# Two dense banks, norms in pieces, and another order of mixer, gathers and scatters in a macaron block on one core

### What is the reference?

```python
# x: (4, 1024, 128); 8 experts, top 2; w1 (8, 128, 256), w2 (8, 256, 128)
x = x + 0.5 * ffn(layernorm(x), router_w, w1, w2)
x = x + attn(layernorm(x), gate_W, value_W, gamma, beta)
x = x + 0.5 * ffn(layernorm(x), router_w, w1, w2)

def ffn(x, ...):
    topk_vals, topk_idx = top_k(tokens @ router_w.T, 2)
    weights = softmax(topk_vals)
    # all experts: gelu(tokens @ w1[e]) @ w2[e]; the two chosen ones are weighted and added

def attn(x, ...):                      # called the mixer below
    v = x @ value_W.T
    stacked = [v] + [roll(v, -s, axis=1) for s in (-32, -16, -4, -1, 1, 4, 16, 32)]
    gates = sigmoid(x @ gate_W.T)      # 9 x 128 columns
    out = sum(stacked * gates)
    return layernorm(out) * gamma + beta
```

### What was edited?

It does the following:

- ps_d gets two banks (ND = 2), ps_u three instead of four (NU = 3). `dense_down` and `down` wait for the reader of two products ago, not of the last.
- In the dense phase, `norm(2)` is cut into `norm_mean_var`, `inv_std` and `norm_rows`, each between two additions; choices and places move to later additions. Norm, choice and places of sequence 3, its router and its ranks leave the dense phase: norm(3) follows norm2(0), router(3) stands at (2, 2), its ranks at (2, 4).
- Sequence 0's mixer begins at (1, 9) instead of (1, 3), its units stand in blocks of 4, 4, 6 and 6, the last two in stretch 2, its transposed result at (2, 4). Sequence 1's units begin at (2, 7) instead of (2, 10).
- POOL gathers the results of stretch 1 ahead of the scatter of sequence 3, and those of stretch 2 ahead of the scatter of sequence 4.
- In stretches 2 to 6 routers and ranks stand at other pairs, and DVE's order has norms earlier among the gates; `combine_all(4)` comes behind `norm(7)`.
- Rows are loaded in 2 pieces instead of 4, those of stretch 2 at (1, 7). Results are stored once for two pairs.

```diff
-    CHUNKS = 4
+    CHUNKS = 2
-    NU, NTB, NY, NTH, NW = 4, 2, 4, 6, 4
+    NU, ND, NTB, NY, NTH, NW = 3, 2, 2, 4, 6, 4
-    ROUTED = {2: (4, 5, 8), 4: (5, 2, 4), 5: (6, 2, 4), 6: (7, 3, 5)}
+    ROUTER_AT = {(2, 2): 3, (2, 11): 4, (4, 2): 5, (5, 0): 6, (6, 0): 7}
+    RANK_AT = {(2, 4): 3, (3, 1): 4, (4, 4): 5, (5, 2): 6, (6, 2): 7}
-    UNITS_AT = {0: {(1, 3): 2, (1, 4): 3, (1, 5): 3, (1, 6): 3, (1, 7): 3, (1, 8): 3, (1, 9): 3}}
+    UNITS_AT = {0: {(1, 10): 4, (1, 11): 4, (2, 0): 6, (2, 1): 6}}
-    LOAD_AT = {(2, 1): 3, (3, 2): 4, (4, 9): 5, (5, 9): 6, (6, 9): 7}
+    LOAD_AT = {(1, 7): 2, (2, 8): 3, (3, 9): 4, (4, 9): 5, (5, 9): 6, (6, 9): 7}
-    MOVES = [("to", 1), ("to", 2), ("to", 3), ("from", 1), ("to", 4), ("from", 2)]
+    MOVES = [("to", 1), ("to", 2), ("from", 1), ("to", 3), ("from", 2), ("to", 4)]
...
-                sp.wait_ge(s_yread, G + 1)
-                t = tiles_of(G)
-                sp.dma_start(ys_tiles[n % 2][:, 2 * q:2 * q + t, :], y[:, G % NY, 0:t, :]).then_inc(s_ystore[G % NY], 16)
+                sp.wait_ge(s_yread, G + 2)
+                t, r = 2 + tiles_of(G + 1), G % NY // 2
+                sp.dma_start(ys_tiles[n % 2][:, 2 * q:2 * q + t, :], y_tiles[:, 4 * r:4 * r + t, :]).then_inc(s_ystore[r], 16)
...
-                    store_y(pair_of(n, q))
+                    if q % 2:
+                        store_y(pair_of(n, q - 1))
...
-                if G:
-                    pe.wait_ge(s_yread, G)
+                if G >= ND:
+                    pe.wait_ge(s_yread, G - ND + 1)
...
-                if i:
-                    pe.wait_ge(s_dread, i)
-                else:
+                if i >= ND:
+                    pe.wait_ge(s_dread, i - ND + 1)
+                elif i == 0:
                     pe.wait_ge(s_w, 16 * FH)
...
+            def norm_mean_var(n):
                 if n < BATCH:
-                    dve.wait_ge(s_x[b], 16)
-                norm_stats(0, x_seq(b), LN_EPS)
+                    dve.wait_ge(s_x[seq_of(n)], 16)
+                mean_var(0, x_seq(seq_of(n)))
+
+            def norm_rows(n):
...
                 dense_add(i)
-                if i == 3:
-                    norm(2)
+                if i == 4:
+                    norm_mean_var(2)
+                if i == 5:
+                    inv_std(0, LN_EPS)
                 if i == 6:
+                    norm_rows(2)
...
             norm2(0)
-            for u in range(1, U):
+            norm(3)
+            for u in range(1, 7):
                 gate(0, u)
+            choose(3)
+            for u in range(7, U):
+                gate(0, u)
+
+            combine_all(1)
+            places(3)
+            norm2(1)
             out_stats(0)
             out_add(0)
```

More of the change, by code:

```diff
@@ L187, in macaron_program @@
         s_down, s_yread = sem("down_done"), sem("y_copied")
-        s_ystore = [sem(f"y_stored_{r}") for r in range(NY)]
+        s_ystore = [sem(f"y_stored_{r}") for r in range(NY // 2)]
         s_xg = [[sem(f"rows_in_{k}_{c}") for c in range(CHUNKS)] for k in range(2)]
@@ L218, in turn_uses @@
                         keys += [("norm2", NORM2_AT[n, q], k) for k in range(2)]
-                    if n in ROUTED and q == ROUTED[n][1]:
-                        keys += [("route", ROUTED[n][0], k) for k in range(2)]
+                    if (n, q) in ROUTER_AT:
+                        keys += [("route", ROUTER_AT[n, q], k) for k in range(2)]
             return {key: i for i, key in enumerate(keys)}
@@ L485, in _ @@
                         turn_norm2(NORM2_AT[n, q])
-                    if n in ROUTED and q == ROUTED[n][1]:
-                        turn_norm(ROUTED[n][0])
-                        router(ROUTED[n][0])
+                    if (n, q) in ROUTER_AT:
+                        turn_norm(ROUTER_AT[n, q])
+                        router(ROUTER_AT[n, q])
                     s, units = units_at(n, q)
@@ L491, in _ @@
                         mix_unit(s, i)
-                    if n in ROUTED and q == ROUTED[n][2]:
-                        rank(ROUTED[n][0])
+                    if (n, q) in RANK_AT:
+                        rank(RANK_AT[n, q])
                 down(pair_of(n, PAIRS - 1))
@@ L732, in dense_add @@
                     xt = x_res[:, half * HT + j, :]
-                    t = dve.scalar_tensor_tensor(xt, ps_d[:, j * D:(j + 1) * D], w_all[:, 0, e, half * HT + j:half * HT + j + 1],
+                    t = dve.scalar_tensor_tensor(xt, ps_d[:, i % ND, j * D:(j + 1) * D], w_all[:, 0, e, half * HT + j:half * HT + j + 1],
                                                  xt, ALU.mult, ALU.add)
@@ L810, in _ @@
                 dense_add(i)
-                if i == 0:
+                if i == 1:
                     choose(1)
-                if i == 1:
+                if i == 2:
                     places(1)
-                if i == 3:
-                    norm(2)
+                if i == 4:
+                    norm_mean_var(2)
+                if i == 5:
+                    inv_std(0, LN_EPS)
                 if i == 6:
+                    norm_rows(2)
+                if i == 9:
                     choose(2)
-                if i == 8:
+                if i == 11:
                     places(2)
-                if i == 9:
-                    norm(3)
-                if i == 12:
-                    choose(3)
-                if i == 14:
-                    places(3)
             norm2(0)
-            for u in range(1, U):
+            norm(3)
+            for u in range(1, 7):
                 gate(0, u)
+            choose(3)
[4 more added lines that the diff above has]
+            norm2(1)
             out_stats(0)
             out_add(0)
+            gate(1, 1)
             norm(4)
+            gate(1, 2)
+            gate(1, 3)
+            gate(1, 4)
             choose(4)
+            gate(1, 5)
             places(4)
-            combine_all(1)
-            norm2(1)
-            gate(1, 1)
-            gate(1, 2)
-            for u in range(3, U):
+            for u in range(6, U):
                 gate(1, u)
@@ L848, in _ @@
             gate(2, 1)
+            norm(5)
             gate(2, 2)
-            norm(5)
             gate(2, 3)
+            choose(5)
             gate(2, 4)
-            choose(5)
             gate(2, 5)
@@ L863, in _ @@
             gate(3, 1)
+            norm(6)
             gate(3, 2)
-            norm(6)
             gate(3, 3)
@@ L873, in _ @@
                 gate(3, u)
-            combine_all(4)
             out_stats(3)
@@ L878, in _ @@
             norm(7)
+            combine_all(4)
             choose(7)
@@ L900, in gather @@
             def gather(n):
-                for r in range(NY):
+                for r in range(NY // 2):
                     pool.wait_ge(s_ystore[r], 16 * n * (PAIRS // NY))
```

42 lines of the change are left out of this document (23 added, 19 removed).

### What did one profiled run look like?

The page is one execution under the profiler, slowest core; times in us unless marked ns, Lnnn a source line. Parts: engine busy times, 40 slices in busy tenths (PEclk is TensorE's granted clock), DMA queues, the critical chain, the costliest instruction groups (busy, mean ns, idle before and its releaser), DMA issues.

```text
span 504.2 us, 8898 instructions
## 1 busy us (share of the span) xinstructions
PE 371.5 (74%) x2224; PEld 291.8 (58%) x2224; DVE 296.7 (59%) x1114; ACT 187.4 (37%) x418; POOL 223.2 (44%) x232
## 2 busy tenths in 40 slices
PE   1996996988997582898889985999757784268500
PEld 1765775666666582476757774577646783267400
DVE  6766375381688529465699889996996160002011
ACT  1421332336655231464556552555422232033200
POOL 0017327147003715657005767066750767137074
PEclk9989897999999798799999998899976799599955
DMA  8924411425224844239333453734528543666322
GB/s 255 316 71 136 132 31 53 137 58 155 91 84 120 243 121 142 68 93 266 92 105 91 124 145 109 203 107 122 155 88 228 168 135 122 182 165 191 110 79 68
DMA packets 92735, 67.57 MB, mean 134 GB/s; under 512 B 8584, under 2 KB 89104, under 8 KB 92688
## 3 DMA queue, kind: packets, MB, share of 16 engines
q1 hardware_dynamic: 85520, 52.32, 36.3%
q0 software_dynamic: 7168, 14.69, 10.2%
HBM read 43.98 MB, written 23.00 MB: 133 GB/s over the span
## 4 chain that ended last, share of the span: by engine, by line
PE 54%; DVE 19%; issue 10%; POOL 9%; DMA 4%; ACT 3%; POOLq 0%; DVEq 0%; ACTq 0%
PE ps_u L421 13%; PE ps_u L357 13%; PE ps_d L369 10%; POOL xs L896 6%; PE ps_d L452 4%; PE ps_t L347 4%; PE ps_r L390 3%; PE ps_u L441 3%; DVE x_res L742 3%; POOL g L908 3%; DVE x_res L733 2%; DVE xn L649 2%; DVE stats L629 2%; PE ps_t L380 1%; DMA xg<-xs 1%
## 5 line engine op out<-in xcount | busy, mean ns | idle before, releaser
L908 POOL DMA_INDIRECT g<-ys,slot x112 | 112.2, 1002 | 158.2 <-DMA ys<-y 109.9
L896 POOL DMA_INDIRECT xs<-xn,slot x112 | 109.9, 981 | 116.6 <-DVE slot L705 84.6
L357 PE MATMUL ps_u<-xT,w1s 128*128 128x128 f32 x644 | 95.4, 295 | 16.6 <-issue 14.7
L369 PE MATMUL ps_d<-w2s,hT 128*128 x644 | 92.4, 289 | 11.2 <-ACT y L523 10.6
L357 PEld LDWEIGHTS ps_u<-xT,w1s 128*128 128x128 f32 x644 | 87.1, 210 | 20.4 <-issue 18.7
L516 ACT ACTIVATE hT<-ps_u 128x512 f32<-128x512 f32 x84 | 48.7, 579 | 126.8 <-PE ps_d L369 115.8
L369 PEld LDWEIGHTS ps_d<-w2s,hT 128*128 128x128 f32 x644 | 83.6, 201 | 18.0 <-issue 17.7
L742 DVE SCALAR_TENSOR_TENSOR x_res<-g,wk,x_res 128x128 f32<-128x128 f32 x112 | 33.1, 349 | 75.8 <-DMA g<-ys,slot 74.8
L421 PE MATMUL ps_u<-xm,mixT 128*128 128x512 f32 x160 | 76.6, 612 | 0.6 <-ACT xm L500 0.6
L347 PE MATMUL ps_t<-ident,xg 128*128 128x128 f32 x161 | 35.2, 302 | 31.0 <-issue 26.1
L768 DVE SCALAR_TENSOR_TENSOR prod<-th,v_pad 128x1024 f32<-128x1024 f32 x32 | 39.2, 1224 | 20.5 <-ACT th L565 20.1
(11 more groups left out here) (91 smaller groups left out, 307.4 us busy)
## 6 DMA issues: line engine op xcount, KB each, us to landing
w1s<-in_L_ffn_w_dram SPq DMA_DIRECT2D x161, 128.0 KB
ys<-y SPq DMA_DIRECT2D x77, 128.0 KB, 2.3
xg<-xs SPq DMA_DIRECT2D x21, 384.0 KB, 4.4
xs<-zeros SPq DMA_DIRECT2D x10, 256.0 KB, 4.3
xg<-xs SPq DMA_DIRECT2D x7, 320.0 KB, 5.8
x_res<-in_L_attn_x_dram SPq DMA_DIRECT2D x4, 512.0 KB, 4.9
out_dram<-x_res SPq DMA_DIRECT2D x16, 128.0 KB
xs<-xn,slot POOLq DMA_INDIRECT x112
```

The costliest lines, as they stand in the source:

```text
L357: i = pe.matmul(bank[:, c:c + P], w1s[:, G % NW, t, k * P:(k + 1) * P], xT[:, G % 2, t * P:(t + 1) * P], start=True, stop=True)
L369: i = pe.matmul(ps_d[:, t * D:(t + 1) * D], hT[:, G % 2, t, k, :], w2s[:, bass.ds(held[G][t], 1), k * D:(k + 1) * D], start=(k == 0), stop ...
L896: pool.indirect_dma_start(out=xs[n % 2], out_offset=bass.IndirectOffsetOnAxis(ap=slot[:, n % RING, k, j:j + 1], axis=0), in_=xn[:, n % 2, ...
L908: pool.indirect_dma_start(out=g[:, k, j, :], out_offset=None, in_=ys[n % 2], in_offset=bass.IndirectOffsetOnAxis(ap=slot[:, n % RING, k, j ...
```

### What were the times without the change?

| | |
|---|---|
| median of 3 runs | 507.04 us (504.19 to 508.17) |
| profiled execution | 506.24 us |
| its span (first to last instruction) | 504.2 us, so 2.04 us lie around it |
| mean granted PE clock | 0.898 of full speed |
| busy, share of the span | PE 74%, PEld 58%, DVE 59%, ACT 37%, POOL 44% |
| moved by the transfers | 67.57 MB, 134 GB/s in the mean |

### What happened to the run time?

Change in run time: -3.2%.

The changed kernel takes 489.86 us in the median of four runs (487.14 to 493.15), the kernel before 506.52 beside it: a ratio of 0.968 (0.960 to 0.975). Forecast were 487, between 477 and 500. A few runs are slow, over 1.5% above the fastest of their kernel, and the ratios leave them out, so they are not the quotients of the medians shown. The profiled execution took 488.82 us for a span of 487.1.

What follows compares the result with a forecast made beforehand. No engine fills any stretch: a chain bounds it, PE waiting for DVE early, DVE in stretch 4, POOL in 5 to 7. Stretch starts summed to 459.2 at the last gather, plus 25.1: span 484.3, about 487 us, between 477 and 500.

Steps and rivals of the forecast that it cites:

- 7.9 + 2.4: Dense phase, PE: two removed waits of 3.95 and 3.90 us, plus the extra time of the two downs behind them.
- 2.5 for ranks and additions: Dense phase, PE: some 2.5 us of short waits at ranks and additions removed, an estimate between 1 and 3.
- The 1 us put on each longer wait for the clock: PE: about 1 us of clock loss on each of five new or longer waits, bounds 0 and 3.
- the dear case: Waits at (2, 4) and (2, 7): at 3 us of clock loss each, the sum would end 10 us later.
- Stretch 5: POOL: 3 us until last results are stored, 40.4 for gather(4) and scatter(6), 8.2 for rows; next stretch starts at 368.
- The larger first piece: Row loads in 2 pieces: first transpose 1.5 us later at the starts of stretches 4, 6 and 7.
- the SP stalls of the old store order: Stretch 7, SP: 2 us saved by removing these stalls, beside 1.3 saved by the paired store.
- 1 (stretch 2 swallows the dense gain): Stretch 2: one DVE line and PE cold behind both waits lose 9 to 10 us; end 497; chance 0.17.
- 4 (clock): Stretch 1's bare pairs and unit blocks: PE stays at 1.2 GHz, 30 us slower, 517; chance 0.04.
- 2 (the bank frees nothing): Dense phase: three product banks hold the ups back, so 7.9 + 2.4 us of waits stay; 497; chance 0.08.
- 3 (better than summed): Pair steps at 2.3, larger load free, waits without clock loss: some 8 us less, 479; chance 0.11.
- S5: Start of stretch 5, forecast at 316.5 us, against 326.5 before.

Runs made afterwards that it cites:

- the bank alone: The kernel before with two banks for down products and three for up products, nothing else of the change: 491.34 us, 0.974 of the kernel before.
- the second profile: The unedited changed kernel run again in a second series, profiled with a span of 490.8: 492.37 us, 0.970 of the kernel before.
- the run with four pieces: The changed kernel with rows loaded in 4 pieces again instead of 2: 486.76 us, 0.962 of the kernel before.
- router 7 late: The changed kernel with the router of stretch 7 three pairs later, at (6, 3), and its ranks at (6, 5): 0.979 of the kernel before.

### Why was the prediction right, and where it was not?

*Dense phase: right in the sum.* 87.5 forecast, 85.6 and 87.7 in the two profiles. The terms were shared out wrongly: the bank alone took 12.6, not 7.9 + 2.4, since the short waits for additions (the downs' 9.7 less the two long ones: 1.8, of which 1.31 ahead of the last down product) went with it; the forecast had them in its 2.5 for ranks and additions. The pieces of the norm, which the forecast named beside the bank, are not needed.

*Stretches 1 and 2: right.* 39.8 and 75.7 against 39.5 and 75.4, with the waits as given; 42.2 and 75.2 in the second profile. SP's pace without units, put at 2.55 us a pair, came to 2.47 (the loads of two pairs each start at 96.17 and 101.11). The 1 us put on each longer wait for the clock was a fair mean of unequal costs. Behind the 2.15 us of stretch 1 it was nothing (granted clock 1.00). Behind the wait at (2, 4) the clock was 0.51 up to the next down product, 157.92 to 162.51, and these 4.59 us would be some 2.5 at the pace that the same kinds have at full clock: 2.1 lost, which cost the stretch nothing, as PE waits for DVE again at (2, 7). Behind that wait about 1.4 were lost, 0.9 of them on the units, where the sum had 1.2. The Trainium skill (TensorE: Matmul & The Clock Gate, "Why this matters for your kernels") states that idle gaps set the array back to half rate; these rows agree that it happens, and with half to two thirds of the 3 us that the forecast had worked out as the dear case.

*Stretch 5: the step that failed.* "51.5": the slots were there before POOL was free, as forecast, but 54.3 it took. The 3 us until the last results are stored were 4.06, 40.4 for two runs were 42.3 (a start took 2.09, another 1.61 instead of 0.95), and the rows took 8.0 as forecast. The larger first piece was put at 1.5 us; from issue to transpose it is 1.8 at S6 against the bank alone, and 1.5 at S7 against the kernel before. Against the run with four pieces it is 2.2 and 1.9. The Trainium skill (DMA: Bandwidth & Descriptors, "Anatomy of one DMA") gave an estimated 0.9, which no start here shows.

*Stretch 7: 37.6 instead of 35.6* (36.8 in the second profile). The bank alone took 2.6 off the 41.7, where 2 were put; of the 4.1 put on the paired store, SP's stalls and the later first piece only 1.5 came. The 2 us for "the SP stalls of the old store order" are the term that the trace contradicts. In the changed kernel an up product still waits for weights that stand behind the output's store on SP, and runs at the low level of the clock, 1.0 us longer than the next one (the down behind it 0.7):

```profile
435.57 2.05 PE L361 MATMUL ps_u<-xT,w1s 128*128 128x128 f32 x8 [2.24 <-issue]
...
439.25 1.06 PE L361 MATMUL ps_u<-xT,w1s 128*128 128x128 f32 x8
```

*Rivals.* 1 (stretch 2 swallows the dense gain) and 4 (clock) did not come; 2 (the bank frees nothing) is the opposite of what the runs show; 3 (better than summed) holds for the dense phase and stretch 1 by 2 us, and is taken back in stretches 5 and 7.

*What the forecast did not see.* The bank alone is worth the whole change. By the forecast's own terms it brings 13.3 of the 20 us (7.9 and 2.4 in the dense phase, 1.0 in stretch 1, 2 in stretch 7) and the rest of the change 7. The runs give 14.6 to the bank alone and nothing that can be told from zero to the rest. The work moved out of the dense phase and stretch 1 comes back in stretches 2 to 4 (by S5 to within 0.2 us of the bank alone in one profile, 4.6 late in the other), and what the routers gained in stretch 5, the paired stores and larger pieces spent. So the time was right and its shares were not. Part of the agreement is luck: stretches 3, 5 and 7 and the end came out 6.9 us longer than summed, the others 4.1 shorter.

### What carries over to other kernels?

Here a second bank for a product whose reader shares its engine with long work was worth 9 us on top of cutting that work into pieces, and the pieces nothing on top of it. It paid again in the routed passes, which use the same buffer for another reader. Where an engine's idle time has two causes that end together, removing one shows nothing: look in the trace for when the second ends before expecting a gain. Work that is moved along a chain of dependent stretches should be summed up to the next point where the chains meet; here that was S5.

### What did the runs show of the hardware?

The same code takes up to 3 us more or less by S1 (85.5 to 88.4 in the profiles with the changed dense phase). Of the 2.1 us between the two profiles of the changed kernel, 0.4 lie ahead of 37 us and 1.7 in one pair of up products (x4) behind the router of sequence 2 and its 0.40 us of idle time:

```profile
57.13 1.96 PE L445 MATMUL ps_u<-xd,w1d 128*128 128x512 f32 x4
```

```profile
57.53 3.62 PE L445 MATMUL ps_u<-xd,w1d 128*128 128x512 f32 x4
...
118.55 0.68 PE L361 MATMUL ps_u<-xT,w1s 128*128 128x128 f32 x4 [3.37 <-issue]
119.07 1.85 PE L373 MATMUL ps_d<-w2s,hT 128*128 x8
120.71 4.52 PE L425 MATMUL ps_u<-xm,mixT 128*128 128x512 f32 x8
```

The granted clock was 1.00 over the first of these (to 58.93) and 0.52 over the second (to 60.95), with the same work ahead of both. The very first up products (x8, near 16 us) took 5.25, 5.89 and, with router 7 late, 6.59 us, where units of the same size in stretch 1 take 3.60; the granted clock is 1.00 there in all three, so what lengthens them stays open.

And a wait of PE does not set the clock by its length: in stretch 1, behind 2.15 us the four units (x8) took 3.60, behind 3.37 (above) 4.52, and in the run with four pieces behind 2.73:

```profile
115.69 1.19 PE L361 MATMUL ps_u<-xT,w1s 128*128 128x128 f32 x4 [2.73 <-issue]
...
118.38 5.29 PE L425 MATMUL ps_u<-xm,mixT 128*128 128x512 f32 x8
```

while behind 3.31 us with router 7 late they took 3.60 again. The granted clock was 1.00 over the units that took 3.60, and 0.79 and 0.67 over the others. The products right behind the wait can run at the high level and the next ones at the low: behind the 3.37 us the clock was 1.00 over the first row above and 0.52 over the second. For this kernel a single profile is good to some 3 us by S1 and 5 by S2, so S1 and S2 have to be compared before a later stretch is.
